# Softmax sums kept with the attention output and inverted once per half of the tokens, with two heads packed under two, in a cross-attention and expert kernel

**Trace summary.** One profiled execution on the slowest core, in us unless ns is written; L12 is line 12 of the kernel. 1 busy time (PEld: TensorE's weight loads), 2 busy tenths in 40 slices (PEclk: granted clock), 3 DMA queues, 4 the chain that ended last, 5 costly groups with the idle time before them and its releaser, 6 DMA issues.

```text
span 1280.9 us, 25703 instructions
## 1 busy us (share of the span) xinstructions
PE 1196.8 (93%) x8540; PEld 827.2 (65%) x8540; DVE 886.9 (69%) x1743; ACT 595.4 (46%) x981; POOL 599.1 (47%) x536
## 2 busy tenths in 40 slices
PE   5473999999999999999999999897999999999998
PEld 3241656555555555555555555456999999999997
DVE  7472788888888888888888888557545545544544
ACT  4142566666666666666666666514222222222221
POOL 3142346454454554545545455003555655555553
PEclk9596999999999999999999999996999999999999
DMA  8768454554545545445454454811231323131310
GB/s 204 217 161 213 131 165 129 133 160 127 168 122 135 165 127 163 126 132 166 126 155 137 131 159 132 349 46 41 55 86 44 86 44 86 39 78 44 87 44 29
DMA packets 96510, 158.22 MB, mean 124 GB/s; under 512 B 11482, under 2 KB 80458, under 8 KB 95930
## 3 DMA queue, kind: packets, MB, share of 16 engines
q1 hardware_dynamic: 96370, 157.54, 44.7%
q10 hardware_dynamic: 96, 0.10, 0.0%
HBM read 131.50 MB, written 26.10 MB: 123 GB/s over the span
## 4 chain that ended last, share of the span: by engine, by line
PE 81%; DVE 7%; DMA 5%; SPq 3%; issue 2%; ACT 1%; POOL 1%; DVEq 0%; POOLq 0%
PE stp L741 20%; PE sbk L540 13%; PE obk L519 11%; PE misc L554 10%; PE stp L505 10%; PE sbk L727 5%; PE misc L563 3%; DMA k_parts<-kparts 3%; DVE maxp L1138 3%; PE obk L727 2%; PE misc L727 2%; PE stp L648 2%; PE sbk L572 1%; DMA q_parts<-qparts 1%; SPq L390 1%
## 5 line engine op out<-in xcount | busy, mean ns | idle before, releaser
L1138 DVE TENSOR_REDUCE maxp<-sbk 112x1 f32<-112x512 f32 (+1 forms) x768 | 490.7, 672 | 133.5 <-PE sbk L540 132.8
L791 ACT ACTIVATE probs<-stp 128x896 f32<-128x896 f32 (+1 forms) x384 | 338.0, 916 | 77.6 <-PE stp L505 75.3
L940 POOL TENSOR_TENSOR kres<-kvf,kparts 64x512 f32<-64x512 f32 (+1 forms) x96 | 108.5, 1130 | 403.5 <-ACT kvf L782 403.5
L540 PE MATMUL sbk<-kst,qs 109*112 109x512 bf16 (+1 forms) x768 | 279.8, 388 | 16.3 <-DVE maxp L1138 7.5
L741 PE MATMUL stp<-x2parts,wgup 128*128 128x448 f32 x1248 | 274.4, 369 | 0.7 <-issue 0.7
L741 PEld LDWEIGHTS stp<-x2parts,wgup 128*128 128x128 f32 x1248 | 235.2, 189 | 23.0 <-issue 1.1
L554 PE MATMUL misc<-kvin,wkv 128*128 128x512 f32 (+1 forms) x384 | 198.1, 598 | 21.7 <-DMA kvin<-ctx_tr 11.9
L505 PE MATMUL stp<-qb,kst 109*128 109x224 bf16 (+1 forms) x1536 | 205.9, 260 | 2.1 <-ACT probs L791 2.1
L519 PE MATMUL obk<-probs,vaug 128*32 128x224 f32 (+1 forms) x3072 | 188.9, 360 | 19.3 <-ACT probs L791 19.1
L505 PEld LDWEIGHTS stp<-qb,kst 109*128 109x128 bf16 (+1 forms) x1536 | 147.6, 100 | 72.0 <-issue 39.3
L540 PEld LDWEIGHTS sbk<-kst,qs 109*112 109x112 bf16 x768 | 94.3, 129 | 154.3 <-DVE maxp L1138 116.2
(11 more groups left out here) (108 smaller groups left out, 1071.7 us busy)
## 6 DMA issues: line engine op xcount, KB each, us to landing
kvin<-ctx_tr SPq DMA_DIRECT2D x32, 1500.0 KB, 6.2
kst<-k_parts SPq DMA_DIRECT2D x64, 192.0 KB
owned<-shares SPq DMA_DIRECT2D x32, 336.0 KB, 5.7
k_parts<-kparts SPq DMA_DIRECT2D x64, 128.0 KB, 2.7
kst<-k_parts SPq DMA_DIRECT2D x64, 128.0 KB
owned<-shares SPq DMA_DIRECT2D x32, 224.0 KB, 4.9
kst<-k_parts SPq DMA_DIRECT2D x32, 178.5 KB
qst<-q_parts SPq DMA_DIRECT2D x8, 672.0 KB, 9.5
```

The lines of the kernel that those rows point to most:

```text
L540: pe.matmul(sbk[u % 2][0:TQ, 0:ks], qs[n][:, q * TQ:q * TQ + TQ], kst[n][:, q // 2, k0:k0 + ks], start=True, stop=True).then_inc(s_ready, 1)
L791: nc.scalar.activation(probs[c % NPROB][0:ks, :].rearrange("k (a n) -> k a n", a=2), stp[c % 2][0:ks, :, 0:448], ACT.Exp).then_inc(exp_don ...
L940: nc.gpsimd.tensor_tensor(kres[:, 0:ts], kvf[n][0:64, 0:ts], kparts[n][:, 0, 0:ts], ALU.subtract).then_inc(k_cut, 1)
L1138: nc.vector.tensor_reduce(maxp[:, q, t:t + 1], sbk[w[1] % 2][0:TQ, 0:THIRD[t][1]], AX_X, ALU.max).then_inc(max_done, 1)
```

**Timings so far.**

| | before |
|---|---|
| median of three runs | 1283.54 us |
| the profiled execution: time, span | 1282.75 us, 1280.9 us |
| TensorE, VectorE, ScalarE, GpSimd busy, share of the span | 93%, 69%, 46%, 47% |
| four weight loads issued, from | 806.25 us |
| `resid` load issued, landed | 815.98, 838.1 us |
| last batch: first scores, last copy from PSUM | 818.64, 832.11 us |
| output projection begins | 835.00 us |
| layer norm of blocks 1, 2, 3 on VectorE begins | 857.86, 865.53, 871.93 us |
| layer norm of block 3 ends, first matmul of the expert stage | 880.23, 890.80 us |

**Computes.**

```python
def reference(x, ctx, mask, Wq, Wk, Wv, Wo, gate_w, wg, wu, wd, sg, su, sd):
    # attention over the context, with ALiBi slopes
    Q, K, V = layernorm(x) @ Wq, ctx @ Wk, ctx @ Wv
    scores = einsum('bqghd,bkgd->bghqk', Q / 4, K) + m * rel
    w = softmax(where(mask, scores, neg), axis=-1)
    x = x + einsum('bghqk,bkgd->bqghd', w, V).reshape(b, 56, 256) @ Wo
    # experts: 32 of width 96, the top 6 of each token by sigmoid, and a shared one of width 192
    h = layernorm(x)
    s = sigmoid(h @ gate_w); combine = normalised top-6 of s
    act = silu(einsum('td,edf->tef', h, wg)) * einsum('td,edf->tef', h, wu)
    return x + einsum('tef,efd,te->td', act, wd, combine) + silu(h @ sg) * (h @ su) @ sd
```

**Modification.** The sums leave PSUM with the output in one copy and stay in `attn`. For each half of the tokens (16 batches) they are sent to DRAM, read back as 112x128, inverted once, sent to DRAM and spread over the 16 rows of each group. The first half is multiplied on GpSimd and the second on VectorE. Head slots 2 and 3 are then copied by DMA under slots 0 and 1, into the rows that held the sums, and the output projection runs over two slots with 128 live rows each. The load of the residual and the four loads of weights take new places between these transfers, `route` and the later blocks are reordered, and the ORDER table is new.

```diff
-    last u.0 o.0 vt.2 st.0 u.1 st.1 u.2 kv.0.0 u.3 st.2 u.4 x3 st.3 pv.0 o.1 u.5 u.6 kv.0.1 u.7 q3 st.4 st.5 u.8 o.2
-    pv.1 u.9 u.10 pv.2 st.6 u.11 vt.0 u.12 st.7 qb u.13 kv.1.0 u.14 u.15 kv.1.1 o.3 u.16 st.8 u.17 pv.3 u.18
-    vt.1 u.19 st.9 u.20 st.10 u.21 kv.2.0 u.22 u.23 kv.2.1 st.11 pv.4 mx qm c3
+    last u.0 vt.2 u.1 st.0 u.2 st.1 o.0 kv.0.0 u.3 u.4 x3 pv.0 st.2 u.5 st.3 u.6 kv.0.1 u.7 q3 u.8 st.4 st.5 u.9
+    pv.1 u.10 u.11 pv.2 u.12 vt.0 u.13 st.6 st.7 u.14 kv.1.0 u.15 u.16 kv.1.1 u.17 qb pv.3 u.18 vt.1 u.19 st.8
+    u.20 st.9 u.21 kv.2.0 u.22 st.10 u.23 pv.4 st.11 kv.2.1 mx qm c3
...
-UP = list(range(16, 32)) * 2
+HALFT = T // 2
+SP_, SF = 112, G * J * HALFT // 112
...
-        wo = sb("wo", [128, J, D], F32)
+        wo = sb("wo", [128, J // 2, D], F32)
...
-        qparts = [sb(f"qparts{p}", [128, 3, 2, BLK], BF16, att) for p in range(3)]
+        qbuf = sb("qbuf", [128, 3 * 3 * 2 * BLK], BF16, att)
+        qparts = [qbuf[:, p * 6 * BLK:(p + 1) * 6 * BLK].rearrange("r (n m t) -> r n m t", n=3, m=2) for p in range(3)]
         qf = [sb(f"qf{p}", [128, BLK], F32, att) for p in range(2)]
         qres = sb("qres", [128, BLK], F32, att)
-        ssum, srec = (qf[p][:, 0:224] for p in range(2))
+        ssum, srec = (qf[p][0:SP_, 0:SF] for p in range(2))
+        recs = qbuf[:, 0:2 * J * HALFT].bitcast(F32).rearrange("p (j t) -> p j t", j=J)
...
+            def send_sums(n):
+                sync.wait_ge(o_done, 16 * n + 17)
+                for g in range(G):
+                    sync.dma_start(sums_row[n, g:g + 1, :].rearrange("o (j t) -> o j t", j=J),
+                                   attn[32 * g + DH:32 * g + DH + 1, :, n * HALFT:(n + 1) * HALFT]).then_inc(sums_out[n], 16)
+                sync.wait_ge(sums_out[n], 16 * G)
+                sync.dma_start(ssum, sums_row[n].rearrange("g t -> (g t)").rearrange("(p f) -> p f", p=SP_)) \
+                    .then_inc(sums_in[n], 16)
+            def spread_recs(n):
+                sync.wait_ge(recs_done, n + 1)
+                sync.dma_start(recs_row[n].rearrange("g t -> (g t)").rearrange("(p f) -> p f", p=SP_), srec) \
+                    .then_inc(recs_out[n], 16)
+                sync.wait_ge(recs_out[n], 16)
+                if n:
+                    sync.wait_ge(norm_done[1], 1)
+                for g in range(G):
+                    sync.dma_start(recs[32 * g:32 * g + DH, :, :],
+                                   recs_row[n, g].rearrange("(j t) -> j t", j=J).unsqueeze(0).to_broadcast([DH, J, HALFT])) \
+                        .then_inc(recs_in[n], 16)
+            def pack(t):
+                sync.wait_ge(norm_done[t], 1)
+                c = slice(t * BLK, t * BLK + BLK)
+                for g in range(G):
+                    sync.dma_start(attn[32 * g + DH:32 * g + 2 * DH, 0:2, c], attn[32 * g:32 * g + DH, 2:4, c]) \
+                        .then_inc(packed[t], 16)
+            send_sums(0)
+            spread_recs(0)
+            sync.wait_ge(st_ready, NC * (B - 1))
+            sync.wait_ge(vt_ready, 3 * B)
+            sync.wait_ge(k_cut, 9 * B)
+            sync.dma_start(resid[:, :, :], x_tr.rearrange("(h p) t -> p h t", p=128)).then_inc(resid_in, 16)
+            pack(0)
+            pack(1)
             sync.wait_ge(qs_done, B)
             sync.wait_ge(kv_ready, 3 * B)
             sync.wait_ge(kvin_in[0], 16 * (B // 2 + 1))
             sync.wait_ge(kvin_in[1], 16 * (B // 2))
-            for n, (a, z) in enumerate(WP):
+            def load_weights(n):
+                a, z = WP[n]
                 sync.dma_start(wmoe[:, a:z], w_moe[:, a:z]).then_inc(w_in[n], 16)
-            sync.wait_ge(st_ready, NC * (B - 1))
-            sync.wait_ge(vt_ready, 3 * B)
-            sync.wait_ge(k_cut, 9 * B)
-            sync.dma_start(resid[:, :, :], x_tr.rearrange("(h p) t -> p h t", p=128)).then_inc(resid_in, 16)
+            load_weights(NWP - 1)
+            load_weights(0)
+            send_sums(1)
+            spread_recs(1)
+            pack(2)
+            pack(3)
+            for n in range(1, NWP - 1):
+                load_weights(n)
...
-                    for j in range(J):
+                    for j in range(J // 2):
                         mm = pe.matmul(stp[0][:, h, 0:BLK], wo[:, j, h * 128:h * 128 + 128],
-                                       attn[:, j, t * BLK:t * BLK + BLK], start=(j == 0), stop=(j == J - 1))
+                                       attn[:, j, t * BLK:t * BLK + BLK], start=(j == 0), stop=(j == J // 2 - 1))
...
-            pe.wait_ge(norm_step, 4 * B)
+            pe.wait_ge(exp_done, NC * B + CREDIT)
+            pe.wait_ge(o_done, B + 1)
             project_out(0)
             project_out(1)
             turn_x1(0)
-            project_out(2)
             turn_x1(1)
             turn_x2(0)
+            route(0)
+            project_out(2)
             project_out(3)
             turn_x1(2)
-            route(0)
             turn_x2(1)
+            route(1)
...
+            pool.wait_ge(recs_in[0], 16 * G)
+            for t in range(2):
+                o = attn[:, :, t * BLK:t * BLK + BLK]
+                nc.gpsimd.tensor_tensor(o, o, recs[:, :, t * BLK:t * BLK + BLK], ALU.mult).then_inc(norm_done[t], 1)
...
-            def finish(b, n):
-                if n == 0:
-                    dve.wait_ge(pv_ready, b + 1)
-                    nc.vector.tensor_copy(attn[:, :, bass.ds(b * NQ, NQ)],
-                                          obk[:, 0:224].rearrange("p (j q) -> p j q", j=J)).then_inc(norm_step, 1)
-                    nc.vector.stream_shuffle(ssum, obk[:, 0:224], UP).then_inc(o_done, 1)
-                elif n < 3:
-                    if n == 1:
-                        dve.wait_ge(o_done, b + 2)
-                    c = slice((n - 1) * 112, n * 112)
-                    nc.vector.reciprocal(srec[:, c], ssum[:, c]).then_inc(norm_step, 1)
-                else:
-                    o = attn[:, :, bass.ds(b * NQ, NQ)]
-                    dve.wait_ge(norm_step, 4 * b + 3)
-                    nc.vector.tensor_tensor(o, o, srec.rearrange("p (j q) -> p j q", j=J), ALU.mult) \
-                        .then_inc(norm_step, 1)
+            def finish(b):
+                dve.wait_ge(pv_ready, b + 1)
+                nc.vector.tensor_copy(attn[:, :, bass.ds(b * NQ, NQ)],
+                                      obk[:, 0:224].rearrange("p (j q) -> p j q", j=J)).then_inc(o_done, 1)
+            def invert_sums(n):
+                dve.wait_ge(sums_in[n], 16)
+                if n:
+                    dve.wait_ge(recs_out[0], 16)
+                nc.vector.reciprocal(srec, ssum).then_inc(recs_done, 1)
             def part(b, i, p, now=False, nxt=False, turn=False, kv=False, end=False):
                 bn = b + 1
+                if isinstance(b, int) and b == B - 1:
+                    invert_sums(0)
...
+            def normalise(t):
+                c = slice(t % 2 * BLK, t % 2 * BLK + BLK)
+                o = attn[:, :, t * BLK:t * BLK + BLK]
+                dve.wait_ge(recs_in[1], 16 * G)
+                nc.vector.tensor_tensor(o, o, recs[:, :, c], ALU.mult).then_inc(norm_done[t], 1)
             add_attention(0)
+            invert_sums(1)
             add_attention(1)
             norm(0)
+            normalise(2)
+            normalise(3)
+            norm(1)
...
-    wo = np.pad(f(L0_xattn_Wo).reshape(G, J, DH, D).transpose(0, 2, 1, 3), ((0, 0), (0, DH), (0, 0), (0, 0)))
+    wo = f(L0_xattn_Wo).reshape(G, 2, J // 2, DH, D).transpose(0, 1, 3, 2, 4)
...
```

More of the change, by code:

```diff
@@ L209, in build @@
         alive_row = nc.dram_tensor("alive_row", (B, 1), F32, kind="Internal").ap()
+        sums_row = nc.dram_tensor("sums_row", (2, G, J * HALFT), F32, kind="Internal").ap()
+        recs_row = nc.dram_tensor("recs_row", (2, G, J * HALFT), F32, kind="Internal").ap()
         shares = nc.dram_tensor("shares", (E, T), F32, kind="Internal").ap()
@@ L257, in build @@
         o_done = sem("o_done")
-        norm_step = sem("norm_step")
+        sums_out = [sem(f"sums_out{n}") for n in range(2)]
+        sums_in = [sem(f"sums_in{n}") for n in range(2)]
+        recs_done = sem("recs_done")
+        recs_out = [sem(f"recs_out{n}") for n in range(2)]
+        recs_in = [sem(f"recs_in{n}") for n in range(2)]
+        norm_done = [sem(f"norm_done{t}") for t in range(NBLK)]
+        packed = [sem(f"packed{t}") for t in range(NBLK)]
         y_ready = sem("y_ready")
@@ L642, in project_out @@
             def project_out(t):
+                pe.wait_ge(packed[t], 16 * G)
                 for h in range(2):
@@ L697, in _ @@
             turn_x1(0)
-            project_out(2)
             turn_x1(1)
             turn_x2(0)
+            route(0)
+            project_out(2)
             project_out(3)
             turn_x1(2)
-            route(0)
             turn_x2(1)
+            route(1)
             turn_x1(3)
-            route(1)
             turn_x2(2)
@@ L1150, in part @@
                     elif w[0] == "o":
```

(11 more changed lines are left out.)

**After the run.** Slower: a run takes 1.6% more time than it did.

The changed kernel takes 1304.04 us (median of 4 runs, 1302.69 to 1304.94) against 1283.19 us for the kernel before on the same chip: a ratio of 1.0161, 95% interval 1.0144 to 1.0179, some 21 us slower. The prediction was 1285.5 us with a range of 1272 to 1295 us. The profiled execution has a span of 1301.6 us, against 1280.9 us.

What follows compares the result with a forecast made beforehand. The prediction took TensorE to bound the attention loop; from 1283.5 us it subtracted 8 for the loop and 2 for batch 30 and added 12 for the tail, giving 1285.5 us, range 1272 to 1295 us.

Steps and rivals of the forecast that it cites:

- The loop sets its pace by TensorE: In the 32 attention batches TensorE is busy 99.38 of 100 us, VectorE 84.29; about 2.5 us less VectorE work lies nearly all off the path.
- The loop gives back 8 us: In attention, short gaps before score matmuls that waited for a maximum close by 0.25 us a batch, 8 us in all.
- the shorter batch 30 another 2: In batch 30, without projections, VectorE was busy 17.72 of 20 us and TensorE 16.89, so its relief gives 2 us.
- The queue delivers in order: In the tail, the second half's sums wait about 12 us behind two weight loads, holding VectorE before it adds block 1.
- The expert stage starts 12 us later relative to the last batch: After attention, queue wait, transfers and later norms outweigh the halved projection, delaying the expert stage by 12 us.
- the multiply: In the tail, GpSimd normalises the first half as two blocks of 128x1792 in about 9 us.
- the four transfers in a row: After the queue wait, four more transfers follow serially: sums in, reciprocals out and spread, pack.
- a row that starts later: In the middle stage, norms of blocks 1 to 3, each 6.5 to 8.3 us of VectorE, start only after the reciprocals return.
- The way to a clearly slower time: The full TensorE loop gains nothing and the tail loses 12 us: 1294 us; slower by over 0.2% had chance 0.40.
- The output projection halves: In the middle stage, the output projection falls from 26 to 13 us.

**Why the prediction was wrong.**

The prediction said 1285.5 us, no change to speak of; the measured time is 1304.0 us against 1283.2. The main cause is the second half's normalisation after the last batch: its sums must travel through DRAM twice before half of the tokens can be projected, two weight loads of 5 MB stand ahead of them on the queue, and VectorE and TensorE stand meanwhile. From the last copy out of PSUM to the first expert matmul there are 84.8 us where there were 58.7. Of these 26.1 us, 10.6 went when the two weight loads were moved behind the second half's transfers (1292.7 us), and 5.7 more when the round trip was left out as well (1288.1 us; the intervals of these two times overlap). The last 9.8 us lie behind the multiply, in the packs and projections of blocks 2 and 3. An order of the middle stage made for it gave 3.6 us back on top of the moved weights (1290.1 us, the intervals overlap). The rest of the 9.8 is read from the traces and no run took it away: a pack that lands 4.3 us after its multiply, and matmuls at the low clock.

**The loop sets its pace by TensorE, and 2.5 us a batch less on VectorE lie nearly all off the path: right.** TensorE was busy 99.4 of 100 us, and 99.6 after. With the order table of before and VectorE relieved, 27 batches of the loop took 620.9 us, as before.

**The loop gives back 8 us, the shorter batch 30 another 2: both too large, and wrong in reason.** Attention as a whole ended 6.3 us earlier. The loop gave 4.8 us of it, 0.18 us a batch instead of 0.25; 1.1 us came ahead of the loop's first copy and 0.4 behind its last. The relief of VectorE alone gave the loop nothing, as the run with the old table shows; the 4.8 us came with the new places of the work in the table, and only 1.5 of them are idle time of TensorE. The gaps could not have given 8 us: TensorE's idle time in those 27 batches was 4.2 us in all, and the prediction's own row, 99.38 of 100 us, comes to much the same. Batch 30, from one copy to the next, took 19.1 us instead of 20.5, with a reciprocal of 0.95 us now ahead of its copy; the last batch took 14.5 instead of 13.4. The two together took 33.6 us instead of 33.9, and 33.7 with the old table, so of the 1.4 us that batch 30 gained the last one gave 1.1 back.

**The queue delivers in order, and the second sums wait about 12 us behind two weight loads, with VectorE behind them: right.** They took 12.2 us from the last issue to landing and VectorE stood for 12.3 us. With the two loads moved behind, the idle time before the inversion fell from 12.3 to 1.7 us, and the stretch to the expert stage by 10.6 us. The Trainium skill, on the page "DMA: Bandwidth & Descriptors", section "Queues, rings and completion order", is narrower: each of the DMA engines consumes a queue's descriptors in ring order, even though completion need not follow that order. The trace agrees with the first half, since the loads were issued at 833.4 and 833.9 us and landed 8.9 and 13.9 us later, and the sums landed at 848.5 us, behind both; no run here shows a transfer that overtook another.

**The expert stage starts 12 us later relative to the last batch: this is the step that failed, a term mis-sized, 26.1 us measured.** The queue wait alone had used up the whole 12 us. What came ahead of it and behind it was named in part and given no size of its own:

- The wait began late. The last copy was done at 826.2 us, but the second sums were issued from 834.4 us, since Sync first had to issue the packs of blocks 0 and 1, the second of them after GpSimd's multiply, and two weight loads. The prediction had the multiply (9 us, measured 7.9) and the loads some 20 us after the start of the last batch (measured 22), but nothing of it in the sum. What an earlier issue is worth was not tried by itself; where the packs were left out and the sums issued 0.5 us after the start of the last copy, the second half's multiply came 2.5 us earlier.
- The spread of the reciprocals, 4 transfers of 224 KB, took 7.7 us from the last issue to landing, and 8.6 us for the first half, where the prediction gave the four transfers in a row no time of their own. From 850 to 860 us the queue moved 98 GB/s, where it moved 429 between 840 and 845 us with the weights on it.
- Block 2's projection came late: after its multiply and pack, and behind the routing of block 0, which waited 11.2 us for a ScalarE copy that stood behind the square root of block 1's norm. From the end of block 1's norm to the start of block 2's passed 10.6 us, where the kernel before had 1.2. The prediction counted the norms as a row that starts later, not as a row with a hole in it. With block 2's projection alone put ahead of the routing nothing was gained (1294.5 us), since block 3's stayed behind it; with both blocks ahead and block 2's norm ahead of block 3's addition it was the 3.6 us above.
- The halved projection was counted as 13 us for 26; it took 18.1. It came in two bursts, at 831 and 873 us, each after a wait of TensorE, and each had a granted clock of 0.50 for its first stretch, the lower of the two levels (1.2 of 2.4 GHz); the kernel before had it once, at 837 us. Between the bursts TensorE stood from 858.7 to 869.9 us. The same matmuls take 737 ns on average instead of 570. The Trainium skill, "TensorE: Matmul & The Clock Gate", section "What's actually happening", puts it that "the default state is throttled, and activity releases the throttle"; the rows agree, 0.50 with 0.09 of 10 us busy, and 1.00 throughout the loop.

**The way to a clearly slower time was named: the loop gains nothing and the tail loses its 12 us, 1294 us.** Its direction was right and its reason was not: the loop did gain, and the tail lost more than twice as much. The same 12 us stood in the likeliest case and in the worst one, so that the range had no room for an error in the term that carried the result; it ended at 1295 us.

**The output projection halves, so the packing pays: not settled.** With the packing undone, on top of the moved weights, the stretch to the expert stage was 4.6 us longer and the kernel took 1297.4 us against 1292.7, but the intervals of these two overlap. The 4.6 us are a balance: 7.1 us lost from the second half's multiply on, and 2.5 us won ahead of it, where the sums no longer stood behind packs.

**What to carry to other kernels.**

Here 2.5 us a batch taken off VectorE, which wasn't the bottleneck, were worth nothing by themselves in the loop, and the same work came back as a batch at a stage boundary, where transfers, inversion and multiply were serial and TensorE came back from its waits with a low clock. When small transfers on the path share a queue with bulk loads, put the bulk loads behind them and check when the bulk is really needed; here that one move gave 10.6 of 26.1 us back. Look also at what the issuing engine waits for ahead of them: here the sums were issued 8 us after they were ready. Before a gain is put on gaps, add up the idle time there is: it was 4.2 us where 8 were hoped for. And when a prediction names a chain, give every link its own duration from a row of the same kind, and look at what in-order engines put between the links.

**What the runs showed of the hardware that was not expected.**

- A spread of reciprocals, where each of 16 rows reads the same 14 KB from DRAM, 4 transfers of 224 KB, took 6.5 to 7.5 us (median from issue to landing, in three places) with little else on the queue, about as long as the 1500 KB transfers of the context in the loop (6.4 us). Why was not tested.
- A multiply of 128x1792 took 3.96 us on GpSimd and 2.02 us on VectorE; 128x448 on GpSimd takes 1.15 us, so four times the size costs 3.4 times as much.
- Issuing the 4 small packs of block 1 kept Sync for 0.58 to 0.59 us each, 2.4 us in all, and the weight loads and the second half's sums stood behind these issues.
- 8 matmul records of the projection took 6.34 us at a granted clock of 0.50 after TensorE had waited for 14.7 us, and the next 8, of the same shape, 3.17 us at 1.00. These are the two levels of its clock, 1.2 and 2.4 GHz.
